# Selective scan on one core: GpSimd makes three of the products delta*u*B per chunk instead of two, VectorE five instead of six, and TensorE makes its transposes for the next chunk at the head of a slot

### What does this kernel compute?

```python
delta = softplus(dlt @ W_dt.T + b_dt)          # 4096 x 512
A = -jnp.exp(A_log)                            # 512 x 16
deltaA = jnp.exp(jnp.einsum('bld,dn->bldn', delta, A))
dBu = jnp.einsum('bld,bln,bld->bldn', delta, Bm, u)
def step(state, inp):
    dA_t, dBu_t, C_t = inp
    state = dA_t * state + dBu_t
    y_t = jnp.einsum('bdn,bn->bd', state, C_t)
    return (state, y_t)
_, ys = lax.scan(step, init, ...)              # over the 4096 rows
y = (ys + u * D_param) * silu(z)
```

### Which lines change?

GpSimd makes the products of slots 1, 3 and 11, where it made those of 9 and 11. VectorE makes those of 0, 2, 8, 9 and 10. GpSimd makes the four blocks of du for the next chunk after the hC of slots 5, 6, 7 and 9 instead of 6, 7, 9 and 10. A product for slot T + 3 still follows the hC of slot T, so those of slots 1, 3 and 11 follow the hC of slots 14 (of the chunk before), 0 and 8; the one of slot 1 of the first chunk is made ahead of the loop. TensorE makes its transposes of the next chunk's B (slot 11) and du (slots 12 to 15) at the head of the slot, before the turn-back and the addition of n = 0; they stood after those of n = 3 and n = 1.

```diff
-    POOL_Q = (9, 11)
+    POOL_Q = (1, 3, 11)
     DVE_Q = [q for q in range(Q) if q // ND in B_G and q not in POOL_Q]
-    DU_AT = {6: 0, 7: 1, 9: 2, 10: 3}
+    DU_AT = {5: 0, 6: 1, 7: 2, 9: 3}
...
                 for d in range(ND):
                     delta_u(0, d)
+                for T in POOL_AT:
+                    if T < 3:
+                        product(T)
                 for T in range(NT):
...
                     for n in range(GN):
+                        if T < NT and c + 1 < NC and n == 0:
+                            if q == 11:
+                                turn_rows(c + 1)
+                            elif q >= 12:
+                                turn_du(c + 1, q - 12)
                         if T < NT and kind(T) == "PE":
                             turn_back(T, n)
                         if T >= LAG:
                             add_state(T - LAG, n)
-                        if T < NT and c + 1 < NC:
-                            if q == 11 and n == 3:
-                                turn_rows(c + 1)
-                            elif q >= 12 and n == 1:
-                                turn_du(c + 1, q - 12)
```

### Where does the old version spend its time?

How to read it: one execution, slowest core, us unless ns; L and a number is a source line. 1 busy time by engine, 2 the same in 40 slices (tenths; PEclk the granted TensorE clock), 3 DMA queues, 4 the chain that set the end, 5 groups by cost and what they waited for, 6 DMA issues and landing times. The chain is left out here.

```text
span 3583.9 us, 46729 instructions
## 1 busy us (share of the span) xinstructions
PE 3083.9 (86%) x14616; PEld 1365.2 (38%) x14617; DVE 2656.9 (74%) x4941; ACT 2033.9 (57%) x4072; POOL 1013.5 (28%) x860
## 2 busy tenths in 40 slices
PE   8958778778778689999999999999999997729993
PEld 3324334334335454223333333333333323616662
DVE  6768898888894548888888888998876763613335
ACT  6866666666661134666777777677777765202221
POOL 0018777788873124110011000110000103230003
PEclk9869899898889899999999999999999999759997
DMA  3352344343423136000010001100000002541113
GB/s 145 121 171 77 111 104 105 81 102 89 114 63 124 61 96 179 19 7 13 16 39 19 7 7 38 29 13 7 20 3 3 4 2 68 187 162 32 32 32 103
DMA packets 176451, 233.42 MB, mean 65 GB/s; under 512 B 34946, under 2 KB 112004, under 8 KB 175860
## 3 DMA queue, kind: packets, MB, share of 16 engines
q1 hardware_dynamic: 169732, 208.97, 20.6%
q0 software_dynamic: 6512, 21.89, 1.7%
HBM read 156.76 MB, written 73.66 MB: 64 GB/s over the span
## 5 line engine op out<-in xcount | busy, mean ns | idle before, releaser
L1555 ACT ACTIVATE xt<-s_p 128x512 f32<-128x512 f32 (+3 forms) x2304 | 1114.9, 582 | 483.1 <-PE s_p L1451 481.5
L1577 DVE TENSOR_REDUCE s_mx<-s_p 128x1 f32<-128x512 f32 x1792 | 1096.7, 680 | 170.0 <-PE s_p L1440 169.7
L1440 PE MATMUL s_p<-s_ks,s_qs 96*128 96x512 bf16 (+3 forms) x2304 | 821.7, 366 | 36.3 <-DVE s_mx L1577 27.9
L1451 PE MATMUL s_p<-s_qs,s_ks 99*128 99x512 bf16 (+3 forms) x2304 | 821.6, 365 | 20.4 <-ACT xt L1555 11.0
L691 PE MATMUL s_p_y<-s_hC,ident 128*128 128x512 f32 x1024 | 552.5, 658 | 146.7 <-POOL s_hC L529 146.6
L529 POOL TENSOR_TENSOR s_hC<-s_h,s_rep_c 128x2048 f32<-128x2048 f32 x128 | 580.4, 4536 | 177.8 <-DVE s_h L645 131.0
L1406 POOL TENSOR_SCALAR_AFFINE_SELECT xt<-xt 128x128 f32<-128x128 f32 x512 | 150.7, 294 | 1445.7 <-ACT xt L1555 1420.7
L1470 PE MATMUL s_p_oT<-xt,s_v 128*17 128x512 f32 (+3 forms) x4608 | 517.0, 565 | 0.0
L1440 PEld LDWEIGHTS s_p<-s_ks,s_qs 96*128 96x128 bf16 x2304 | 223.1, 97 | 525.4 <-DVE s_mx L1577 298.3
L645 DVE TENSOR_TENSOR_SCAN s_h<-s_dA,s_state,s_p_op 128x512 f32<-128x512 f32 x256 | 326.2, 1278 | 85.6 <-ACT s_state L572 49.8
L1451 PEld LDWEIGHTS s_p<-s_qs,s_ks 99*128 99x128 bf16 x2304 | 222.1, 97 | 343.6 <-ACT xt L1555 233.5
(11 more groups left out here) (225 smaller groups left out, 2926.7 us busy)
## 6 DMA issues: line engine op xcount, KB each, us to landing
s_rep_c<-bc SPq DMA_DIRECT2D x32, 1024.0 KB, 8.9
s_rep_b<-bc SPq DMA_DIRECT2D x16, 1024.0 KB, 8.5
qk<-s_ks SPq DMA_DIRECT2D x66, 128.0 KB
sz<-s_sz SPq DMA_DIRECT2D x32, 256.0 KB, 2.3
u<-s_u SPq DMA_DIRECT2D x32, 256.0 KB, 2.4
delta<-s_delta SPq DMA_DIRECT2D x32, 256.0 KB, 2.0
s_delta<-delta SPq DMA_DIRECT2D x32, 256.0 KB, 3.0
s_u<-u SPq DMA_DIRECT2D x32, 256.0 KB, 3.5
```

The source lines that it names most:

```text
L1440: mm = nc.tensor.matmul(p[:, 0:w], qs[0:SR, q_slot(ph), hh * TC + i * P:hh * TC + (i + 1) * P], ks[0:SR, k_slot(G, kc), hh * TC:hh * TC + ...
L1451: nc.tensor.matmul(p_2[k % R2B][:, off:TC], ks[0:SR + 3, k_slot(G, g), hh * TC + x * P:hh * TC + (x + 1) * P], qs[0:SR + 3, q_slot(ph), hh ...
L1555: nc.scalar.activation(pt[j % RPQ][:, hh, off:TC], p_2[k % R2B][:, off:TC], ACT.Exp, scale=DH ** -0.5).then_inc(exp_ready, 1)
L1577: nc.vector.reduce_max(mx[:, ph % 2, hh * 4 + i, kc:kc + 1], p_1[n % R1B][:, 0:w], AXX).then_inc(s1_taken, 1)
```

### How long did it take before?

| | |
|---|---|
| median of 3 runs | 3592.21 us |
| lowest, highest | 3585.02, 3593.65 us |
| profiled execution, its own time | 3585.74 us |
| its span | 3583.9 us |
| mean granted TensorE clock | 0.923 |
| PE busy | 3083.9 us (86%) |
| DVE busy | 2656.9 us (74%) |
| ACT busy | 2033.9 us (57%) |
| POOL busy | 1013.5 us (28%) |
| state times C on GpSimd (L529) | 128 instructions, 4536 ns each |

### What was expected?

VectorE's scans were taken to set the pace in the scan stage. Per chunk, -2.28 (product), -5.5 (hole) and +1.0 (slot 4) gave -6.8, times 8 chunks -54 us: 3538 us, between 3516 and 3562.

### Faster or slower?

The kernel now needs 1.8% less time.

The kernel after takes 3526.09 us (median of 4 runs, 3520.97 to 3531.18), the kernel before 3589.24 us (4 runs, 3585.02 to 3593.65): a ratio of 0.9824, with a 95% interval of 0.9807 to 0.9841, or 63 us less.

A forecast was written before the change was run, and what follows sets the result against it.

The forecast's parts named there:

- The hole at slot 12: VectorE's wait of about 7.5 us per chunk, put down to TensorE's late hC of slot 9 and slow additions (6.69 us).
- The hole of 7.5 us shrinks to 2: VectorE's wait at the head of slot 12 falls from 7.5 us to 2, saving 5.5 us per chunk.
- GpSimd's lag shrinks by about 7 us: In group 2, with slot 9's product out of GpSimd's queue and VectorE's slot 9 2.28 us longer, its lag shrinks about 7 us.
- The transposes of the next chunk's du: On TensorE, these cost the same 0.45 us a slot wherever they stand.
- Slot 4 costs 1.0 us more: GpSimd's product after slot 0 delays the hC of slot 1, which may cost about 1 us at slot 4.
- One VectorE product fewer saves 2.28 us: In the scan stage VectorE makes one product fewer, counted as -2.28 us per chunk.
- GpSimd late at slot 4: Other side: GpSimd late and TensorE's clock low there, second 7.5 us hole, first stays: +5.2 per chunk, 3634 us; slower 0.04.

### Why was the prediction right, and where its terms were off?

The forecast was 3538 us, between 3516 and 3562, and faster with a chance of 0.93. Measured were 3526.09 us against 3589.24, a ratio of 0.9824 [0.9807, 0.9841].

The main cause is that GpSimd no longer makes the product of slot 9, which stood in its queue ahead of the hC (states times C) of slots 7, 8 and 9. With the loads of all engines kept and only the product of slot 9 exchanged for that of slot 1, the kernel took 3531.97 us against 3587.36: 55.4 us less, where the whole change brings 63. Of these, 38 us lie at slots 12 to 15. Before, the hC of slot 9 ended 0.4 us ahead of the end of slot 11's scans on VectorE. TensorE, in program order, first had to add it, and only then could it turn back the first addend of slot 12. VectorE stood still for 6.3 to 7.8 us in seven of the eight chunks and 4.1 us in the last. After the change that hC ends 5.6 us ahead, and the wait is 0.9 us in five chunks and 1.8 to 2.2 us in three.

- **The hole at slot 12 comes from a late hC and slow additions, not from ScalarE's state copy that the profile names.** Right. With five idle-time matmuls added ahead of those additions they ran at a granted clock of 1.00 (2.4 GHz) instead of 0.55 on average (most of it at 1.2 GHz), 3.70 us instead of 6.69, and the kernel took 3576.56 us against 3587.36. The low level followed 5.25 us of idle TensorE. The Trainium skill, page "TensorE: Matmul & The Clock Gate", section "HAM oscillation — how this bites in real kernels", describes short bursts between longer waits, each of which starts with the clock throttled. The trace agrees for this burst: 0.55 behind the 5.25 us.
- **The hole of 7.5 us shrinks to 2, so 5.5 us are saved.** Right in the difference, in the mean of the eight chunks: slots 12 to 15 with their wait went from 28.62 to 23.18 us, 5.4 less. Both ends were too high by 0.7 to 0.8 us, as the hole was 6.7 us in the mean before and is 1.3 now; that the two errors cancel is luck. In the chunk that the forecast was read from the hole was 7.79 us, and 6.96 us were saved. The step that makes it, that GpSimd's lag shrinks by about 7 us, was too large too: the hC of slot 9 began 7.5 us behind the scans of its slot before and 2.1 us behind them after, 5.4 less.
- **The transposes of the next chunk's du cost 0.45 us a slot wherever they stand.** Right for the slots 13 to 15 (0.48 us). What I left out is the 0.42 us of B's transposes, which now fall into an idle time of TensorE, and that the additions behind them took 5.22 us instead of 6.58 (granted clock 0.70 instead of 0.56). That is worth 0.9 us a chunk at slots 12 to 15 (24.10 us with the transposes at their old places, 23.18 after the change), and nothing in the sum, as slots 4 to 7 pay 0.9 us for it (22.64 and 23.49). With the transposes put back the kernel took 3528.85 us, the kernel after 3526.09, with overlapping intervals. With these transposes moved alone, in the kernel before, it took 3591.90 us, since TensorE then waited 1.84 us for du of the next chunk.
- **Slot 4 costs 1.0 us more.** The mechanism was right: GpSimd's product of slot 3 sits ahead of the hC of slot 1, and TensorE waits for that before it can serve slot 4. The size was near in the mean, as slots 4 to 7 went from 22.8 to 23.5 us, 0.7 more. But the two moves of products pull apart here, which the sum did not have: exchanging the product of slot 9 for that of slot 1 alone shortened the stretch to 21.3 us, and the rest of the change lengthened it by 2.2. In the chunk looked at GpSimd works 35.9 us without a gap, past the start of slot 4, and the additions of slot 1 ran at a granted clock of 0.68 in 5.40 us after a 2.58 us wait. With the transposes at their old places they ran at 1.00 in 3.70 us and slot 4 began at once, but its second scan waited 0.84 us, until TensorE's second turn-back had ended.
- **One VectorE product fewer saves 2.28 us.** Right as work, and too small as a term: the two groups that it touches took 4.53 us less and 1.63 us more, 2.9 less together, mainly as a 0.48 us wait for GpSimd's product went too. This is the largest part of the miss. Little of the work removed reaches the end, though: against the run with six VectorE products and the product of slot 9 moved, the full change is 5.9 us faster (their runs lie at 3530.88 to 3538.43 and 3520.97 to 3531.18 us), of 18 us of work removed. Slots 4 to 7 took 17 of them.
- **GpSimd late at slot 4, a second hole of 7.5 us and the first one kept, 3634 us.** The strongest way to the other side did not happen; a mild form of its first half did, 1.6 us long in five chunks.

A chunk is 7.6 us shorter where the sum said 6.8: 0.6 us of the difference from the VectorE term, 0.3 from slot 4. Over eight chunks that is 7 of the 12 us by which the time was missed. Another 3 us are in the start: the forecast was taken from a median of 3592.21 us, and with a fourth run that median is 3589.24. The last 2 lie within the spread of the runs, some 9 to 10 us between the lowest and the highest of either kernel.

That GpSimd pays for a product twice what VectorE does (4.55 and 2.28 us for 128x2048 in f32) was read from the rows. The Trainium skill, page "GPSIMD Engine Reference", section "Engine selection", has about the same factor of 2 for two-input operations, and the trace agrees. The factor did not decide the result: which results stood behind the product in GpSimd's queue did.

### What carries over to other kernels?

When an engine off the path makes both optional work and a result that others wait for, ask what stands in its queue behind each optional piece, and when that is due. Here a 4.55 us product ahead of three results cost 4.7 us per chunk at slot 12, and the same product placed after slot 14, where GpSimd had about 3 us of slack in each of slots 0 to 3, cost nothing. Spend that slack once: the third product filled it and brought the next wait, so nearly all of the VectorE time it saved was given back (17 of 18 us). And read more than one chunk before you size a term: here the wait ran from 4.1 to 7.8 us in the same kernel.

### What did the runs show of the hardware that I had not expected?

- More work on TensorE made the kernel faster: ten matmul passes of 4.46 us in a wait kept the granted clock at 1.00, and the eight passes after it took 3.70 us instead of 6.69.
- Small shifts of TensorE's work went with a different clock. Two kernels that differ only in the place of a few transposes ran the same eight passes after waits of 2.00 and 2.58 us at a granted clock of 1.00 and 0.68, in 3.70 and 5.40 us. What tipped it was not tried.
